# A state-space stage with folded taps and four heads at once, between two attention stages

## The chip, the cores and the metric

The kernel runs on 8 cores of one Trainium2 chip. Each core computes two of the sixteen batch rows, all alike, without talking to the others. The metric is the time of one execution in microseconds, that of the slowest core.

## What is computed

x has the shape (16, 256, 128) in fp32. Four blocks are added to it one after the other, each on a normalised x:

```python
x = x + L0_attn(layernorm(x))   # latent attention, 16 heads of 8
x = x + L0_ffn(layernorm(x))    # 6 layers: local attention (16 heads, window 32) + gated feed-forward
x = x + L1_attn(layernorm(x))   # state-space block, below
x = x + L1_ffn(layernorm(x))    # 2 layers: local attention (8 heads, window 64) + gated feed-forward
```

The state-space block, cut to what matters (4 heads of 64 channels, state 64, chunks of 64):

```python
z, xBC, dt = split(u @ in_proj_w.T)
dt = softplus(dt + dt_bias)
xBC = silu(sum_k(shift(xBC, 3 - k) * conv_w[:, k]) + conv_b)   # four taps along time
x, Bm, Cm = split(xBC);  X = x * dt;  A = -exp(A_log) * dt
y = C B' * exp(segsum(A)) X  +  C init_states * exp(cumsum(A))  +  D * x
y = y * silu(z)
y = y * rsqrt(mean(y * y) + eps) * norm_w
return y @ out_proj_w.T
```

## The kernel before

It is written engine by engine, each instruction stream in a fixed order, with semaphores between them. A core holds its two sequences (m = 0, 1) of 256 tokens, four tiles of 128 tokens. After the latent attention comes stage `lb` (the 6 layers; a block is one layer of one sequence, so 12 blocks of 2 tiles), then the state-space stage, then stage `ld` (2 layers, 4 blocks). A table of words, `ORDER`, sets in which order the steps of neighbouring blocks stand on each engine: `Q` is a projection into a bank `proj`, `R` turns rotated heads, `S` scores, `P` turned probabilities, `V` values, `O` turned output, `W` the output projection into `acc`, `N` and `B` the LayerNorm's turns, `F` and `D` the feed-forward. A prime says how many blocks back the step belongs. On VectorE `r` sums squares and rotates, on ScalarE `q` squares, on GpSimd `a` adds the rotated halves, `i` is the inverse root of the norms in 14 linked small instructions, `m` multiplies by it.

The state-space stage stands between `lb` and `ld` as straight code over all four tiles at once. `finish()` and `layer_norm()` normalise x (VectorE L853 to L860, GpSimd L544, L545 for the root) and TensorE turns it back. TensorE projects x, B and C in channel layout, ScalarE copies them out (L801), VectorE applies three taps to each of four groups (L1091), ScalarE a Silu (L817). Softplus is an Exp and a Ln on ScalarE (L793, L794). GpSimd builds eight times three masked products of 128x128 for the decays (L621, L622), TensorE sums them head by head into the banks `turn` (`segments(n)`), ScalarE takes the Exp (L811), VectorE multiplies by the scores (L1123) and TensorE forms y in token layout, is then given the normalised y turned (L1578) and the output projection. In every pause of this stage and at the start of `ld`, `keep_busy(n, bank)` puts n matmuls of 128 columns on TensorE whose result nobody reads. The loads of the tables and weights of `ld` are started when `lb` has ended (`sp.wait_ge(s.m_x, 1)`), GpSimd then multiplies its tables (L556, `tables`). At the end both sequences are added to x, turned in one go, copied by ScalarE and stored in one transfer.

Of the kernel before, what the change touches and what calls it, by code (L numbers as in the profile page):

```python
# [5 lines left out]
ALU = mybir.AluOpType  # L6
# [6 lines left out]
P = 128  # L13
# [9 lines left out]
NF = 3  # L23
# [24 lines left out]
    "lb": {  # L48
        "pe": """
            P0.1' V0.0' R1.0' Q0.0 Q0.1 R1.1' V0.1' R1.2' R1.3' Q0.2 S1.0' O0.0' O0.1' S1.1' Q0.3 W0.0' P1.0'  # L50
            Q0.4 V1.0' P1.1' Q0.5 V1.1' Q1.0 O1.0' O1.1' R0.0 W1.0' Q1.1 N0.0' R0.1 Q1.2 R0.2 R0.3 Q1.3 B0.0'
            S0.0 F0.0' F0.1' S0.1 F0.2' Q1.4 D0.0' D0.1' Q1.5 P0.0 D0.2'""",
        "act": """
            e0.1' p0.0' v1.0' p0.1' v1.1' r1.0' q0.0 r1.1' q0.1 r1.2' r1.3' q0.2 o0.0' o0.1' q0.3 e1.0' p1.0'
            e1.1' p1.1' v0.0 q1.0 o1.0' o1.1' v0.1 q1.1 r0.0 r0.1 q1.2 r0.2 r0.3 q1.3 n0.0' w0.0 g0.0' g0.1'
            g0.2' e0.0""",
        "dve": """
            n0.0' n0.1' r0.0 n0.2' n0.3' r0.1 r0.2 m1.0' m1.1' r0.3 n1.0' n1.1' n1.2' n1.3' r1.0 x0.0' l0.0'
            r1.1 k0.0' r1.2 r1.3 e0.0' e0.1' m0.0 e0.2' m0.1 y0.0'""",
        "pool": """  # L60
            i1.0' m1.0' a1.3' m1.1' t0.0' m1.2' m1.3' a0.0 a0.1 a0.2 i0.0 m0.0 m0.1 a0.3 m0.2 m0.3 s0.0' a1.0
            a1.1 a1.2""",
    },
    "ld": {
        "pe": """
            Q0.0'' P0.0''' R1.1''' V0.0''' S1.0''' P0.1''' S1.1''' Q0.1'' V0.1''' P1.0''' Q0.2'' P1.1''' V1.0'''
            O0.0''' V1.1''' Q1.0'' O1.0''' W0.0''' W1.0''' Q1.1'' N0.0''' R0.0'' R0.1'' Q1.2'' S0.0'' B0.0'''
            S0.1'' F0.0''' F0.1''' F0.2''' D0.0''' D0.1''' D0.2''' R1.0''""",
        "act": """
            r1.0''' q0.0'' p0.0''' r1.1''' e0.1''' p0.1''' e1.0''' q0.1'' e1.1''' p1.0''' p1.1''' o0.0''' q1.0''  # L70
            o1.0''' v0.0'' q1.1'' r0.0'' r0.1'' w0.0''' n0.0''' g0.0''' v1.0'' g0.1''' g0.2''' e0.0''""",
        "dve": """
            m0.1''' r0.0'' n0.0''' m1.0''' m1.1''' n0.1''' r0.1'' n1.0''' n1.1''' r1.0'' x0.0''' l0.0''' k0.0'''
            r1.1'' e0.0''' m0.0'' e0.1''' e0.2''' y0.0'''""",
        "pool": """
            a1.0''' i1.0''' m1.0''' a1.1''' m1.1''' a0.0'' t0.0 i0.0'' a0.1'' m0.0'' m0.1'' s0.0'''""",
    },
}
LAG = {"lb": 3, "ld": 3}

# [1624 lines left out]
```

## Time and profile before

| | us |
|---|---|
| median of 3 runs | 729.17 (729.14 to 729.93) |
| the profiled execution | 730.79 |
| its span, slowest core (core 4) | 729.0 |
| spans of the eight cores | 723.3 to 729.0 |
| TensorE / VectorE / ScalarE / GpSimd busy | 663.9 / 499.6 / 398.1 / 415.9 |

The page gives the busy time of each engine over the whole span. The stages have different limits, so the page is only the start: the stretches and the timelines below are of the state-space stage (531.75 to 592.5 us) and of the stage behind it. Matmuls in fp32 show two records each, turns (transposes) one.

### The profile page before, as it was taken

The numbers are of one execution on the slowest core, as the hardware profiler recorded it, in microseconds if no ns is written. First come the engines' busy times: TensorE is split into PE (matmuls) and PEld (weight loads), VectorE is DVE, ScalarE is ACT, GpSimd is POOL, SyncE is SP. The second block draws the span as 40 slices with busy tenths as digits, with TensorE's granted clock in tenths as the row PEclk, the third lists the DMA queues.
The fourth block names the chain that finished last, engine by engine and source line by source line (L and its number), as shares of the span: only waits on it lengthen the run. The fifth ranks groups of instructions, "written<-read, shape, count | busy, mean of one in ns | idle before, by whom it ended". The sixth has DMA issues, their size and how long they took to land.

```text
span 729.0 us, 25211 instructions; the slowest of 8 cores (723.3 to 729.0 us)
## 1 busy us (share of the span) xinstructions
PE 663.9 (91%) x10430; PEld 483.1 (66%) x10438; DVE 499.6 (69%) x1063; ACT 398.1 (55%) x717; POOL 415.9 (57%) x767
## 2 busy tenths in 40 slices
PE   7898889999999999999999999998797977988976
PEld 5676647666767666767666666766667855666765
DVE  3676577878687868787878787875346554576652
ACT  2674265747475747575756574756346123556552
POOL 3000596868686868677877786775036047646530
PEclk9799999999999999999999999999999799999999
DMA  6300621122223322333232322111030030000000
GB/s 142 109 4 2 161 60 36 45 61 71 73 75 88 92 74 73 90 85 88 75 91 74 103 70 68 48 38 47 2 116 1 1 94 1 1 2 1 1 2 15
DMA packets 35217, 41.58 MB, mean 57 GB/s; under 512 B 6520, under 2 KB 19872, under 8 KB 35104
## 3 DMA queue, kind: packets, MB, share of 16 engines
q1 hardware_dynamic: 34672, 39.91, 20.2%
q8 instruction: 83, 1.36, 0.8%
q14 instruction: 30, 0.25, 0.1%
q10 hardware_dynamic: 432, 0.07, 0.1%
HBM read 22.13 MB, written 0.26 MB: 31 GB/s over the span
## 4 chain that ended last, share of the span: by engine, by line
PE 61%; POOL 14%; DVE 12%; issue 7%; ACT 5%; DMA 1%; DVEq 0%; POOLq 0%; ACTq 0%
PE proj L1153 16%; PE acc L1153 12%; PE sc L1153 11%; PE ops L1153 5%; PE turn L1153 5%; PE turn L1304 4%; POOL rcs L581 3%; POOL rcs L594 3%; PE turn L1354 2%; PE turn L1226 2%; PE turn L1405 2%; DVE a_nmax L896 2%; DVE ssq L947 1%; DVE rcs L953 1%; DVE rcs L954 1%
## 5 line engine op out<-in xcount | busy, mean ns | idle before, releaser
L1153 PE MATMUL proj<-wqkv,hT 128*128 128x512 f32 x336 | 175.5, 611 | 12.2 <-DVE rcs L954 8.5
L581 POOL TENSOR_TENSOR rcs<-rcs 128x512 f32<-128x512 f32 x112 | 142.2, 1275 | 55.4 <-DVE rcs L954 54.9
L690 ACT ACTIVATE region<-proj 128x512 f32<-128x512 f32 x112 | 66.9, 597 | 112.4 <-PE proj L1153 112.1
L594 POOL TENSOR_TENSOR rcs<-rcs,inv 128x512 f32<-128x512 f32 x112 | 115.0, 1045 | 2.5
L947 DVE TENSOR_REDUCE ssq<-region 128x8 f32<-128x512 f32 x112 | 75.8, 677 | 48.6 <-PE turn L1304 26.9
L1304 PE MATMUL turn<-ident,rcs 128*128 128x128 f32 x448 | 66.9, 280 | 10.5 <-POOL rcs L594 6.9
L953 DVE TENSOR_TENSOR rcs<-proj,rots 128x512 f32<-128x512 f32 x112 | 76.3, 681 | 0.0
L954 DVE TENSOR_TENSOR rcs<-proj,rots 128x512 f32<-128x512 f32 x112 | 76.2, 681 | 0.0
L1153 PEld LDWEIGHTS proj<-wqkv,hT 128*128 128x128 f32 x336 | 53.3, 190 | 29.8 <-DVE rcs L954 11.7
L1304 PEld LDWEIGHTS turn<-ident,rcs 128*128 128x128 f32 x448 | 50.8, 143 | 31.0 <-POOL rcs L594 17.0
L1153 PE MATMUL sc<-kT,region 64*32 64x64 f32 (+2 forms) x3392 | 59.4, 225 | 5.1 <-issue 4.9
L635 ACT ACTIVATE pbuf<-turn 128x512 f32<-128x512 f32 x68 | 40.6, 598 | 38.8 <-PE turn L1354 26.8
L1153 PEld LDWEIGHTS sc<-kT,region 64*32 64x32 f32 (+1 forms) x3392 | 51.6, 108 | 14.9 <-issue 13.7
L1153 PEld LDWEIGHTS acc<-oT,wo 128*128 128x128 f32 x448 | 53.4, 192 | 8.0 <-issue 6.8
L1153 PE MATMUL acc<-oT,wo 128*128 128x128 f32 x448 | 55.9, 277 | 1.9 <-issue 1.2
L1153 PEld LDWEIGHTS ops<-v_win,pbuf 64*32 64x32 f32 (+1 forms) x1216 | 37.0, 107 | 25.0 <-ACT pbuf L635 20.7
L1153 PE MATMUL turn<-xnT,w 128*128 128x256 f32 (+1 forms) x192 | 48.9, 391 | 3.5 <-DVE region L1027 2.0
L635 ACT ACTIVATE oT<-turn 128x512 f32<-128x512 f32 x68 | 38.0, 596 | 22.2 <-PE turn L1405 19.4
L1153 PE MATMUL ops<-v_tile,pbuf 64*32 64x65 f32 (+1 forms) x576 | 47.8, 227 | 0.9 <-ACT pbuf L635 0.9
L1153 PE MATMUL ops<-v_win,pbuf 64*32 64x65 f32 (+1 forms) x1216 | 46.0, 224 | 2.4 <-DVE o_tok L996 1.7
L723 ACT ACTIVATE pbuf<-pbuf 128x512 f32<-128x512 f32 x64 | 40.1, 628 | 7.1 <-DVE pbuf L967 3.9
L544 POOL TENSOR_SCALAR rstd<-ln_mv 128x4 f32<-128x4 f32 x4 | 0.8, 198 | 73.1 <-DVE ln_mv L856 73.0
(209 smaller groups left out, 1426.4 us busy)
## 6 DMA issues: line engine op xcount, KB each, us to landing
v_win<-v_tile SPq DMA_DIRECT2D x96, 130.0 KB, 2.4
wqkv<-in_L0f_wqkv SPq DMA_DIRECT2D x36, 256.0 KB, 3.2
v_win<-v_tile SPq DMA_DIRECT2D x72, 65.0 KB, 2.1
wo<-in_L0f_wo SPq DMA_DIRECT2D x24, 128.0 KB, 3.7
w<-in_L0f_w SPq DMA_DIRECT2D x6, 341.0 KB
wqkv<-in_L1f_wqkv SPq DMA_DIRECT2D x6, 256.0 KB, 5.4
rows<-in_lb_rows SPq DMA_DIRECT2D x6, 128.0 KB, 4.0
w<-in_L0f_w SPq DMA_DIRECT2D x6, 128.0 KB
```

The source lines that it names most:

```text
L581: pool.tensor_tensor(rc[k % 4], rc[k % 4], rs[k % 4], ALU.add).then_inc(c.summed, 1)
L594: pool.tensor_tensor(v, v, f, ALU.mult).then_inc(c.roped, 1)
L635: return act.activation(out_, in_, ACT.Copy)
L690: act.activation(sq[k % 2], proj[(u * c.J + j) % 2][:], ACT.Square).then_inc(c.sq_ready, 1)
L723: act.activation(p, p, ACT.Exp).then_inc(c.p_ready, 1)
L896: dve.tensor_reduce(a_nmax[n % A_BANKS][:], a_sc[n % A_BANKS][:].rearrange("p (h k) -> p h k", h=2), AX_X, ALU.max, negate=True).then_inc( ...
L947: dve.tensor_reduce(ssq[:, u % 2, 8 * j:8 * j + 8], sq[k % 2].rearrange("p (h d) -> p h d", d=HD), AX_X, ALU.add).then_inc(c.sum_ready, 1)
L953: dve.tensor_tensor(rc[k % 4].rearrange("p (h r d) -> p h r d", r=2, d=HD // 2), q, tab[0], ALU.mult)
L954: dve.tensor_tensor(rs[k % 4].rearrange("p (h r d) -> p h r d", r=2, d=HD // 2), q[:, :, ::-1, :], tab[1], ALU.mult).then_inc(c.rotated, 1)
L1153: return pe.matmul(o, l, r, start=start, stop=stop, skip_group_check=True)
L1226: last = pe.transpose(turn[n % 2][:, i * P:(i + 1) * P], prob[n % NP_][:, i * P:(i + 1) * P], ident[:])
L1304: last = pe.transpose(turn[j % 2][:, i * P:(i + 1) * P], rc[(u * QK + j) % 4][:, i * P:(i + 1) * P], ident[:])
```

## The change

The state-space stage is written as steps too, and all steps from the last block of `lb` (b11) over the two sequences of the state-space stage (m0, m1) to the four blocks of `ld` (d0 to d3) stand in one written order, `TURN`. In it the stages follow each other: m0 begins behind b11's last matmul, m1 is turned behind m0's last turn, and d0 starts behind m1. In each state-space step:

- The four taps are folded into the input projection: `m_wk` holds the projection times each tap (GpSimd makes it at the start of the kernel), and TensorE adds four shifted products and the bias in the bank. x comes out in token layout (`X`), B and C in channel layout (`C`). Silu is written as v (1 + tanh v) with halved weights.
- The decays of four heads come from one matmul of 512 columns per tile pair (`S`), from products with `upper` that VectorE makes (`a`), and one Exp each (`f`).
- y is added up in channel layout in one bank (`Y`): offset through the identity, D x, and twelve products with 64 channels as the stationary side. The output projection follows on the unscaled product, the root scales its result in the residual add (`u`). Sums of squares come from TensorE (`N`).
- `finish()` and all dummies of this stage and of the start of `ld` are gone. Tables, mask, rows and weights of `ld` are loaded during the last layer of `lb` and its tables are built on GpSimd within m0.
- The end is done per sequence: turn, one VectorE add, store. GpSimd adds x_all in the last two blocks of `lb` (`x`).
- In the latent attention 15 dummies are added.

```diff
+                if kind == "C":
+                    pe.wait_ge(s.m_w, 17)
+                    bank = claim("C", (s.m_bc, m + 1))
+                    for k in range(M_TAPS):
+                        mm(bank[:, 0:S], m_wk[:, k, M_INNER:NCONV], tap(k), start=(k == 0), stop=False)
+                    mm(bank[:, 0:S], m_cb[:, M_INNER:NCONV], upper[0:1, 0:S], start=False).then_inc(s.m_dtf, 1)
+                if kind == "X":
+                    bank = claim("X", (s.m_xs, 2 * m + 1))
+                    for t in range(TS):
+                        o = bank[:, t * M_INNER:(t + 1) * M_INNER]
+                        for k in range(M_TAPS):
+                            mm(o, tap(k, t, P), m_wk[:, k, 0:M_INNER], start=(k == 0), stop=False)
+                        last = mm(o, upper[0:1, 0:P], m_cb[:, 0:M_INNER], start=False)
+                    last.then_inc(s.m_xf, 1)
...
+                if kind == "S":
+                    pe.wait_ge(s.m_decay, TS * m + min(i + 1, TS))
+                    bank = claim("S", (s.m_L, 3 * m + i + 1), j=i)
+                    if i < TS:
+                        last = mm(bank[:], strict[:], m_aU[m][i])
+                    else:
+                        mm(bank[:], strict[:], m_a[:, m, 0, :].rearrange("p (h o) -> p h o", o=1).to_broadcast([P, M_HEADS, P]), stop=False)
+                        last = mm(bank[:], ONE, m_aU[m][1], start=False)
...
+                    pe.wait_ge(s.m_M, 3 * m + i + 1)
+                    ku, qu = ((0, 0), (1, 1), (0, 1))[i]
+                    for h in range(M_HEADS):
+                        r = HD * (h % 2)
+                        lo = S * (h // 2) + P * qu
+                        last = mm(bank[r:r + HD, lo:lo + P], m_xdt[m][:, ku, HD * h:HD * (h + 1)], m_M[m][:, i, P * h:P * (h + 1)],
+                                  start=False, stop=(i != 1))
...
+            pe.wait_ge(s.a_lqk_st, 2)
+            keep_busy(4, ops)
             pe.wait_ge(s.a_lqk_st, 3)
+            keep_busy(2, ops)
             pe.wait_ge(s.a_qm_st, A_SUB)
...
                 if m >= 1:
                     a_values(m - 1)
+                else:
+                    keep_busy(5, ops)
+                    pe.wait_ge(s.a_less, 1)
+                    keep_busy(4, ops)
...
-            keep_busy(6, proj[1])
-            pe.wait_ge(s.m_g, T)
-            keep_busy(4, proj[1])
-            pe.wait_ge(s.m_ssr, T)
-            keep_busy(5, proj[1])
-            pe.wait_ge(s.rstd_ready, 4)
-            keep_busy(3, proj[1])
-            pe.wait_ge(s.m_yn, T)
...
-                    if u == 0 and j >= 2:
+                    if c is lb and u == 0 and j >= 2:
                         keep_busy(4, ops)
```

How the change moves TensorE's instructions, in two places. First the end of the stage's first part. Before, on TensorE, from the last product of y of both sequences to the turns of the normalised y:

```order
L1153 MATMUL acc<-region,pbuf1 128x64 x2
L1153 MATMUL proj1<-ident 128x128 [waits s_m_L_st]
L1153 MATMUL proj1<-ident 128x128 x5
L1153 MATMUL proj1<-ident 128x128 [waits s_m_g]
L1153 MATMUL proj1<-ident 128x128 x3
L1153 MATMUL proj1<-ident 128x128 [waits s_m_ssr]
L1153 MATMUL proj1<-ident 128x128 x4
L1153 MATMUL proj1<-ident 128x128 [waits s_rstd_ready]
L1578 MATMUL turn0<-ident,region 128x128 [waits s_m_yn]
```

After, on TensorE, from the last products of y of sequence 0 (`proj0<-wqkv,rcs`) over its output projection, its sums of squares and its turn to the first steps of sequence 1 (banks `acc` and `ops`):

```order
L1319 MATMUL proj0<-wqkv,rcs 64x128 [waits s_m_M]
L1319 MATMUL proj1<-m_wout,rcs 128x128 [waits s_m_sz,s_m_g]
L1319 MATMUL proj0<-upper,rcs 128x1 [waits s_m_g,s_m_gg]
L1323 MATMUL proj0<-ident,ln_h 128x128 [waits s_m_ms,s_m_normed]
L1323 MATMUL acc<-ident,xnT 128x128 [waits lb_xi_ready,s_m_normed,s_m_xn]
L1319 MATMUL ops<-m_win,m_xn 128x4 [waits s_m_normed,s_m_xn]
L1319 MATMUL acc<-m_xn,region 128x256 [waits s_m_xn,s_m_w]
L1319 MATMUL acc<-upper,m_cb 128x256
L1319 MATMUL ops<-region,m_xn 128x256 [waits s_m_nv]
```

The dummies between the waits are gone, and no step of sequence 1 stands between the waits of sequence 0's tail. Second the start of stage `ld`. Before, on TensorE, from its first projection (`proj<-wqkv,hT`) to the first scores (`sc0`); `ops<-ident` are dummies, L1304 turns heads:

```order
L1153 MATMUL proj0<-wqkv,hT 128x512 [waits ld_h_bot,ld_h_top,ld_w_qkv0]
L1153 MATMUL proj1<-wqkv,hT 128x512
L1153 MATMUL ops<-ident 128x128 x4
L1153 MATMUL proj0<-wqkv,hT 128x512 [waits ld_rotated]
L1153 MATMUL proj1<-wqkv,hT 128x512 [waits ld_h_bot,ld_rotated,ld_h_top,ld_w_qkv0]
L1153 MATMUL proj0<-wqkv,hT 128x512 [waits ld_v_stored]
L1153 MATMUL ops<-ident 128x128 x8
L1304 MATMUL turn0<-ident,rcs 128x128 [waits ld_roped]
L1304 MATMUL turn1<-ident,rcs 128x128 [waits ld_roped]
L1153 MATMUL proj1<-wqkv,hT 128x512 [waits ld_rotated]
L1153 MATMUL sc0<-mask,identb 128x512 [waits ld_qk_stored]
```

After, the same place:

```order
L1319 MATMUL proj0<-wqkv,hT 128x512 [waits ld_h_bot,s_m_xi,ld_h_top,ld_w_qkv0]
L1319 MATMUL proj1<-wqkv,hT 128x512 [waits s_m_stats]
L1319 MATMUL proj0<-wqkv,hT 128x512 [waits ld_rotated]
L1319 MATMUL proj1<-wqkv,hT 128x512 [waits ld_h_bot,ld_rotated,ld_h_top,ld_w_qkv0]
L1319 MATMUL proj0<-wqkv,hT 128x512 [waits ld_v_stored]
L1319 MATMUL proj1<-wqkv,hT 128x512 [waits ld_rotated]
L1319 MATMUL proj0<-wqkv,hT 128x512 [waits ld_h_bot,ld_rotated,ld_h_top,ld_w_qkv0]
L1485 MATMUL turn0<-ident,rcs 128x128 [waits s_m_L,ld_roped]
L1319 MATMUL proj1<-wqkv,hT 128x512 [waits ld_v_stored]
L1485 MATMUL turn1<-ident,rcs 128x128 [waits s_m_L,ld_roped]
L1319 MATMUL sc0<-mask,identb 128x512 [waits s_m_ecum,ld_qk_stored]
```

The sixth projection of block d0 stands ahead of the first turned heads now, and the seventh and eighth, the first two of block d1, around them; two more follow before the probabilities of d0 are turned.

## Rows read from the trace of the kernel before

**Rows 1.** The head of the page.
```profile
span 729.0 us, 25211 instructions; the slowest of 8 cores (723.3 to 729.0 us)
```
**Rows 2.** Stretches: length, each engine's busy us (instructions), TensorE's granted clock, DMA share, GB/s.
```profile
531.75:592.50 60.75, 53.86 (x330) 45.26 (x329) 33.69 (x77) 22.90 (x44) 21.22 (x36) 0.89 0.14 36
592.50:616.50 24.00, 16.82 (x101) 10.43 (x104) 12.36 (x22) 8.72 (x16) 16.62 (x37) 0.93 0.26 70
...
644.65:673.10 28.45, 26.01 (x244) 18.58 (x246) 19.71 (x42) 16.82 (x30) 16.36 (x38) 1.00 0.01 1
```
**Rows 3.** Chain that ended last, end of stage `lb`: start us, us, what.
```profile
522.46 0.51 DVE ln_st L1009 x2
...
523.63 0.74 POOL ff_rstd L599
524.40 0.74 DVE ln_h L1019 x2
525.18 0.45 PE acc L1157 x2
...
531.01 0.71 PE acc L1153 x2
```
**Rows 4.** Timeline of TensorE: start us, us, engine, line, operation, out<-in, shape, records.
```profile
539.47 1.05 PE L1153 MATMUL acc<-m_win,xnT 128*128 128x4 f32 x8
...
542.27 1.93 PE L1153 MATMUL sc<-xnT,m_win 128*64 128x512 f32 x4
...
565.30 1.13 PE L1153 MATMUL sc<-m_init,region 64*128 64x256 f32 x4
...
571.18 2.07 PE L1153 MATMUL sc<-m_init,region 64*128 64x256 f32 x4
...
25.50 2.15 PE L1153 MATMUL ops<-oT,rcs 128*32 128x128 f32 x64
```
**Rows 5.** Timeline of VectorE in the state-space stage, the taps and a product.
```profile
544.02 9.88 DVE L1091 SCALAR_TENSOR_TENSOR region<-oT,m_cw,region 128x512 f32<-128x512 f32 x12 [0.40 <-ACT region L801]
559.09 0.69 DVE L1097 TENSOR_TENSOR region<-sc,m_dt 128x512 f32<-128x512 f32 x1 [5.19 <-PE sc L1532]
```
**Rows 6.** Timeline of ScalarE, the softplus.
```profile
541.18 0.22 ACT L793 ACTIVATE m_e<-m_nv 128x16 f32<-128x16 f32 x1 [1.77 <-DVE m_nv L1075]
541.42 1.28 ACT L794 ACT_TABLE_LOAD   x1
542.71 0.22 ACT L794 ACTIVATE m_e<-m_e 128x16 f32<-128x16 f32 x1
```
**Rows 7.** Stretches of 1.5 us in the state-space stage, the granted clock behind POOL's column.
```profile
553.50:555.00 1.50, 1.14 (x9) 0.95 (x9) 0.40 (x1) 0.39 (x1) 1.50 (x4) 1.00 0.00 0
555.00:556.50 1.50, 1.50 (x7) 1.50 (x8) 0.00 (x0) 1.47 (x3) 1.50 (x5) 0.51 0.00 0
...
558.00:559.50 1.50, 1.49 (x12) 1.25 (x10) 0.41 (x1) 1.50 (x4) 0.10 (x1) 0.85 0.00 0
...
568.50:570.00 1.50, 1.47 (x8) 1.47 (x8) 0.45 (x1) 0.00 (x0) 0.00 (x0) 0.56 0.00 0
...
577.50:579.00 1.50, 1.50 (x9) 1.50 (x9) 0.22 (x1) 0.91 (x4) 0.20 (x1) 0.53 0.00 0
```
**Rows 8.** The same in the latent attention, the first and last with a lowered clock.
```profile
15.00:16.50 1.50, 0.76 (x10) 0.63 (x12) 1.50 (x6) 0.00 (x0) 0.00 (x0) 0.74 0.76 88
...
25.50:27.00 1.50, 1.50 (x52) 1.47 (x52) 1.36 (x3) 0.64 (x2) 0.00 (x0) 0.85 0.00 0
```
**Rows 9.** Timelines of GpSimd and of TensorE at the start of stage `ld`.
```profile
595.36 1.27 POOL L556 TENSOR_TENSOR rots<-rot,rows 128x512 f32<-128x512 f32 x1 [5.10 <-DMA rows<-in_ld_rows]
...
612.27 0.66 PE L1304 MATMUL turn<-ident,rcs 128*128 128x128 f32 x4 [2.56 <-POOL rcs L594]
```
**Rows 10.** Chain that ended last, the end of the kernel.
```profile
723.63 0.50 DVE xi_all L1042
...
725.65 0.60 ACT xin L635
```

More of the change, by code:

```diff
@@ L64 @@
[L64 to L77, printed above, removed]
-}
@@ L383, in build @@
+        m_scores = [wo[:, m, 4:7, :].rearrange("p i n -> p (i n)") for m in range(B)]
         out_sb = xin
@@ L846, in _ @@
+            for n in range(lb.N):
+                for word in steps(ORDER["act"], n, lb.N):
+                    lb_step(*word)
+            for stage, kind, b, t, i in moves(TURN["act"]):
+                if stage == "m":
+                    state_space(kind, b, i)
+                else:
+                    {"b": lb_step, "d": ld_step}[stage](kind, b, TS * b + t, i)
+            act.wait_ge(s.out_done, 16 * B)
         @block.vector
@@ new lines, in end @@
+            def end(m):
+                dve.wait_ge(s.m_t, B + m + 1)
+                rows_ = slice(TS * m, TS * (m + 1))
+                dve.tensor_tensor(out_sb[:, rows_, :], turn[m][:, 0:S].rearrange("p (t d) -> p t d", t=TS), m_tok[:, rows_, :],
+                                  ALU.add).then_inc(s.fin_st, 1)
+            for n in range(B):
+                dve.tensor_scalar(hT[0:64, n, PAD:PAD + S], seq(xi_all, n)[0:64, :], 1.0, None, ALU.mult).then_inc(lb.h_top, 1)
+            masks(lb, s.lb_c)
@@ new lines, in _ @@
+            lb_step, ld_step = layers(lb), layers(ld)
+            for n in range(lb.N):
+                for word in steps(ORDER["dve"], n, lb.N):
+                    lb_step(*word)
+            for stage, kind, b, t, i in moves(TURN["dve"]):
+                if stage == "m":
+                    state_space(kind, b, i)
+                elif kind == "M":
+                    masks(ld, s.ld_c)
+                elif kind == "z":
+                    end(b % B)
+                else:
+                    {"b": lb_step, "d": ld_step}[stage](kind, b, TS * b + t, i)
@@ new lines, in end @@
+            def end(m):
+                pe.wait_ge(ld.xi_ready, ld.N - B + m + 1)
+                take_turn(m, s.fin_st, m + 1)
+                turn_tiles(turn[m], lambda t: seq(xi_all, m)[:, t * P:(t + 1) * P], TS).then_inc(s.m_t, 1)
+            pe.wait_ge(s.identb_ready, 1)
+            lb_step, ld_step = layers(lb), layers(ld)
+            for n in range(lb.N):
+                for word in steps(ORDER["pe"], n, lb.N):
+                    lb_step(*word)
+            for stage, kind, b, t, i in moves(TURN["pe"]):
+                if stage == "m":
+                    state_space(kind, b, i)
+                elif kind == "Z":
+                    end(b % B)
+                else:
+                    {"b": lb_step, "d": ld_step}[stage](kind, b, TS * b + t, i)
```

963 lines of the change are left out of this document (550 added, 413 removed).

## The prediction

> **What bounds the kernel now.** I read first the page's head: the slowest core's span is 729.0 us [rows 1], the profiled execution took 730.79 us, so 1.8 us lie around the span; the median of the three timed runs is 729.17, 1.6 below that execution. I make the sum against the execution and then carry the difference over to the median. Second, the busy time by stretch [rows 2]: the reader is to see three parts. The state-space stage, from the last feed-forward matmul of the first attention stage to the first projection of the second, lasts 60.75 us (531.75 to 592.5), with VectorE busy 33.7, ScalarE 22.9, GpSimd 21.2: no engine is full, it is a chain. TensorE's 53.9 busy us there count the 63 dummy matmuls that the code puts there to keep it busy, so they say little. Then 24 us of start of the second attention stage (TensorE 16.8 busy, dummies included), then three blocks of 28.4 us in which TensorE is busy 26.0: that part is bound by TensorE. Third, the chain of waits and the timelines [rows 3 to 6] give me the durations of single steps, and fourth, narrow stretches show the granted clock [rows 7, 8], which matters because the change takes the dummies away.
>
> **Part A, the state-space stage at the full clock.** The change removes the shared LayerNorm over four tiles, the taps on VectorE (12 instructions, 9.88 us [rows 5]), the 24 GpSimd products for the decays, and the turning back of the output. It adds, per sequence, 15 matmuls of 256 columns and runs sequence 0 to its end before sequence 1 is turned (the two orders above). So the stage is twice one chain. I add it up from 531.75.
>
> Unit prices. An fp32 matmul of 512 columns: two of them took 1.93 us, 0.24 of it the drain of the last, so 0.85 each back to back; 256 columns 0.43, 128 columns 0.21 [rows 4]. Where only four columns move, four took 1.05, so 0.20 each. Matmuls into different column groups overlap: 32 matmuls of 128 columns in 32-column groups took 2.15 us instead of 6.8 [rows 4]. VectorE on 128x512 takes 0.69 [rows 5], ScalarE 0.60 [rows 10]. From statistics to the start of normalising two tiles 1.94 us, normalising 0.74, turning them 0.45, one root instruction 0.74 [rows 3].
>
> Head of sequence 0: turn beside the last residual add (to 532.3), statistics and root 1.9, normalise 0.75, turn 0.5, store with its hand-over 0.5: 536.0, that is 4.3 us.
> Middle: TensorE has dt 0.4, B and C 5 x 0.43, x 10 x 0.43, two segment sums 1.7: 8.5 us without a pause, if the decays are there. They are: Exp and Ln with two table loads of 1.28 [rows 6] end about 3.0 after the head, the decay products 1.8 later, while the segment sums start at 6.8. Then cumulative sums 6 x 0.21, initial states 0.85, wait for the Exp 0.1, scores 0.65, wait for the offset product 0.3, third segment sum 1.7, its drain and Exp before the bank is free 0.95, gate 0.85, then identity and D terms 1.7, twelve matmuls in two column groups 12 x 0.21 / 2 = 1.3, drain 0.2. Sum 18.4.
> Tail: product with the gate 0.7, output projection 0.95, sum of squares 1.0, its scaling 0.25, root 0.8, residual 0.85, statistics 0.85, root 1.05, normalise 0.7, turn 0.45: 7.6. Sequence 1's own root stands behind sequence 0's on GpSimd and its normalising behind sequence 0's on VectorE, so its head costs 1.6 more rather than 4.3. Sum: 4.3 + 18.4 + 7.6 + 1.6 + 18.4 + 7.6 = 57.9, so the first projection of the second stage starts at 589.7 instead of 592.5: **-2.8 us**. That is a small gain for so large a rewrite: the 9.9 us of taps on VectorE and the GpSimd products are paid back with 13 us of tap matmuls on the path and with the tail twice.
> Bounds of A: if the two column groups don't overlap here, +2.6; if the waits on banks that I placed are half as long, -1.5.
>
> A rule of the Trainium skill speaks against the change here (ScalarE: Activation LUTs, What ACT_TABLE_LOAD costs): each switch of table costs the load and a drain of about 1.38 us behind it. By that page, which is an estimate from its figure, sequence 0's tanh of x would be 1.8 us later and the sum 1.8 higher. The row in this trace has 1.31 us between the end of Exp and the start of Ln, the load of 1.28 in it [rows 6]; I go by the row.
>
> **Part B, the clock in the stage.** Before, where TensorE had been busy 1.14 of 1.5 us and less in the stretches ahead, the clock fell to half at 555.0; it fell again at 568.5, and stayed there until 579 [rows 7]: 10 us at 1.2 GHz while the matmuls were small. At half clock the four records of the initial states took 2.07 us instead of 1.13 [rows 4]. After, nothing keeps TensorE busy in the heads and tails: 1.4 us of work in the 4.3 us of head 0, and 2.9 in the 9.2 us between the middles. What TensorE meets next is dense (8.5 us), so I expect half clock at its start and recovery, as in the first fall, which lasted 3.5 us (555.0 to 558.5). Head 0 is short, so it may not fall: 0.6 x 1.7 = 1.0. Between the middles it surely falls and some of tail and head run slowly too: 0.8 + 2.5. Sum **+4.3 us**, bounds 1.7 (one short fall) and 7.8 (two long ones with both middles' matmuls slow).
>
> **Part C, the start of the second stage.** Its tables, mask and weights are loaded and built earlier. Before, GpSimd built a table at 595.36 for 1.27 us ahead of its first sum [rows 9]; the rotated input came only shortly ahead of that, so I take -0.3 (bounds 0 and -1.3). Hidden anyway were the weights. The dummies are gone there too: after the second tail the first projection runs at half clock. One projection of 0.85 more, and a quarter of a microsecond in the drains: **+1.1 - 0.3 = +0.8**, bounds -1.3 and +3 (the turned heads and scores slow too).
>
> **Part D, the order in the second stage.** Four projections of the next block now stand ahead of the turned heads of the first block. Before, TensorE stood idle there, 2.56 us in front of one group of transposes alone [rows 9], for GpSimd's inverse root. Three of them fit: 3 x 0.86 = -2.6. Later blocks: 28.45 - 26.01 = 2.44 us idle each [rows 2]; the new order puts score and transpose work between the last W2 matmul and the next projection, which waited for the residual. I take 0.9 for two blocks, -1.8. Together **-4.4 us**; bounds 0 (VectorE and GpSimd set the start, so nothing is won) and -7.
>
> **Part E, the end.** Before: add 0.5, second add over both sequences, turn of four tiles, ScalarE copy, to 726.3 [rows 10], then the store. After: only sequence 1's two tiles, the second add folded into the last VectorE step. From 723.6 the add of 0.7 goes and turn and copy shrink by 0.3: **-1.0 us**, bounds -0.8 and -1.4. The layer add to x_all moved to GpSimd (one 256-column sum per sequence), beside the feed-forward: nothing while GpSimd waits there, 0.7 if not.
>
> **Part F, the first attention.** Fifteen dummies are added, six of them ahead of the first scores. The clock was at half from 15.3 us to 25.7 [rows 8]. The six cost 0.6 at full clock and up to 1.8 at half; a clock kept up gives back half of 4.1 us of scores and transposes. I take **-0.6**, bounds -1.6 and +1.2. GpSimd's folding of taps into the projection runs while GpSimd is idle.
>
> Sum: -2.8 + 4.3 + 0.8 - 4.4 - 1.0 - 0.6 = -3.7 us. Against the profiled execution 727.1; against the median 729.17, **725.5 us**.
>
> **The rivals.** *Slower, by the clock.* The place is the dense part behind each head, and the start of the second stage. If each of the three falls lasts as long as two of the short ones, 7 us, it costs 3.5 each, with 0.8 for tail and head: 11.3 instead of my 5.4, and the time is 731.4. For it: the 10 us fall at 568.5. Against it: that one had small matmuls behind it, and here come full ones. It decides once the clock costs over 9.1 us in all. *No difference, since the second stage doesn't get shorter.* GpSimd has two serial inverse roots at the start, and if they and VectorE set when the heads come, the projections ahead only fill idle time that comes back later. D is then 0: 729.9. *Much faster.* The clock falls only once (1.7 instead of 5.4) and the order removes most of the idle time (-7 instead of -4.4): 719.2. *The rule on table loads above* would give 727.3; I hold it for unlikely, 3 in 100, as the row contradicts it, and it lies in my range.
>
> **How the numbers follow.** Forecast 0.46, slow clock 0.21, no gain in the second stage 0.18, much faster 0.12, table loads 0.03. What a measurement of this kernel can tell from no change is about 0.2%, 1.5 us, so faster is under 727.7 and slower over 730.6. The forecast's own spread is about 3 us, so four fifths of it lie under 727.7; with much faster and table loads that makes 0.52 faster. Same: a fifth of the forecast's rest and most of the no-gain case, 0.22. Slower: the slow clock and the tail of the no-gain case, 0.26. Range 719.0 to 732.5: below it lies half of the much faster case, above it the slow clock with column groups that don't overlap.
>
> **What would show each step.** A: the first projection of the second stage within 61 us of the last W2 matmul, the tap matmuls of x about 4.3 us in a row, sequence 1's taps some 27 us behind sequence 0's. B: the granted clock at 0.5 at the start of the second taps, back within 7 us. C and D: the second block's first projections ahead of the first transposes, and blocks of 27.5 instead of 28.4 us. E: one microsecond from the last residual to the last add. F: no fall, or one of under 4 us, between 15 and 26 us. The prediction is wrong if the middle shows pauses of TensorE that I haven't placed (a bank that comes free late), or if the second stage's blocks keep their 28.4 us.

## The result, and the profile after

The changed kernel takes 745.41 us (median of four runs, 744.26 to 746.96) where the kernel before, run beside it, takes 729.17 (median of three): **2.1% slower**, estimated ratio 1.0211, 95% interval 1.0183 to 1.0239. The forecast was 725.5, the range ended at 732.5. Executions in which the chip gave one die a lower clock than the other are left out of every comparison below.

The profiled execution took 744.26 us, the shortest of the four; its slowest core is core 0. The head of the page:

```profile
span 742.4 us, 25040 instructions; the slowest of 8 cores (734.4 to 742.4 us)
```

Every block has a mark that is easy to find in the timelines of both kernels: the start of VectorE's normalising behind the second LayerNorm (L1019 before, L1144 after). I call it N, N0 for the first block of `lb` and N11 for its last, N12 to N15 for the four blocks of `ld`. With the end of the last W2 product and the start of `ld`'s first projection they cut the span into pieces. Means over the eight cores, in us:

| piece | before | after | difference |
|---|---|---|---|
| start to N0 (latent attention, first block) | 128.5 | 127.1 | -1.4 |
| N0 to N10 (ten blocks of `lb`) | 359.2 | 360.1 | +0.9 |
| N10 to N11 (`lb`'s last block, in the new order) | 33.7 | 40.4 | **+6.7** |
| N11 to the last W2 product | 7.3 | 7.8 | +0.5 |
| W2 to `ld`'s first projection (state-space stage) | 60.7 | 68.5 | **+7.8** |
| first projection to N12 | 40.7 | 39.9 | -0.8 |
| N12 to N15 | 83.2 | 83.3 | +0.1 |
| N15 to the end | 12.7 | 11.1 | -1.6 |
| mean span | 726.0 | 738.2 | +12.2 |

Two pieces, 14.5 us together, are more than the whole loss, one of them in a block whose steps the prediction had not costed at all.

The same stretches as in [rows 2], core 0 (length, busy us of TensorE, its weight loads, VectorE, ScalarE, GpSimd, granted clock, DMA share, GB/s):

```profile
537.05:608.30 71.25, 55.09 (x249) 37.75 (x248) 26.59 (x69) 18.26 (x30) 14.70 (x19) 0.82 0.07 13
608.30:632.30 24.00, 18.40 (x82) 8.14 (x82) 15.39 (x26) 9.74 (x18) 16.74 (x38) 0.84 0.00 1
648.06:676.17 28.11, 26.28 (x250) 18.29 (x247) 19.44 (x41) 17.46 (x29) 15.33 (x38) 1.00 0.01 1
```

VectorE and GpSimd have less to do in the stage, 26.6 and 14.7 us instead of 33.7 and 21.2, as the change wants. TensorE's granted clock is 0.82 there instead of 0.89, and the stage is longer. A block of `ld` is 28.1 instead of 28.4 us.

Where the clock was, in the stage and (last two rows) in the latent attention, where [rows 8] had 0.74 and 0.85:

```profile
539.00:542.00 3.00, 1.53 (x9) 1.32 (x9) 0.73 (x2) 1.32 (x2) 0.34 (x1) 0.84 0.02 5
542.00:545.00 3.00, 3.00 (x8) 2.46 (x9) 0.97 (x6) 2.75 (x5) 0.00 (x0) 0.50 0.00 0
...
548.00:551.00 3.00, 3.00 (x8) 1.99 (x7) 0.18 (x1) 0.00 (x0) 0.66 (x1) 0.50 0.27 17
551.00:554.00 3.00, 3.00 (x12) 1.75 (x11) 0.00 (x0) 0.00 (x0) 0.00 (x0) 0.96 0.97 199
...
572.00:575.00 3.00, 1.14 (x4) 0.58 (x4) 1.56 (x6) 0.38 (x1) 2.92 (x6) 0.50 0.00 0
...
584.00:587.00 3.00, 3.00 (x10) 1.82 (x10) 0.00 (x0) 0.00 (x0) 0.00 (x0) 0.77 0.00 0
...
15.00:16.50 1.50, 1.34 (x15) 1.15 (x17) 1.50 (x5) 0.00 (x0) 1.50 (x3) 1.00 1.06 274
25.50:27.00 1.50, 1.23 (x10) 0.84 (x9) 1.50 (x3) 1.50 (x5) 0.00 (x0) 1.00 0.11 45
```

TensorE is busy without a gap from 542 on, and the clock still stays at 1.2 GHz until 551. The cores differ. In stretches of half a microsecond, the clock is below 0.8 in the first head for 3.5 us on cores 2, 5 and 7, for 7 on 1, 3 and 6, for 10.5 on 0 and 4; between the two sequences for 10.5 us on cores 3 and 6, 13.5 to 14 on the others; at the start of `ld` for 10 to 10.5 on all. The stage is 71.3 us long where the sum of the first two is most (24.5 us, cores 0 and 4) and 66.3 where the second is shortest (cores 3 and 6). The sum alone does not give the length: cores 2, 5 and 7 have the same 17 to 17.5 us as 3 and 6, and take 68.1, so it also counts which matmuls stand under the slow clock. The timeline of TensorE shows what that costs: the same eight records of tap products, first at half clock, then at full clock; then the second sequence's, and `ld`'s projections at half and at full clock.

```profile
541.97 3.76 PE L1319 MATMUL proj<-m_xn,region 128*128 128x256 f32 x8
...
551.49 1.99 PE L1319 MATMUL proj<-region,m_xn 128*128 128x256 f32 x8
...
576.55 3.76 PE L1319 MATMUL acc<-m_xn,region 128*128 128x256 f32 x8
...
608.26 3.62 PE L1319 MATMUL proj<-wqkv,hT 128*128 128x512 f32 x4
...
618.30 1.98 PE L1319 MATMUL proj<-wqkv,hT 128*128 128x512 f32 x4 [1.78 <-ACT v_win L765]
```

In the last block of `lb` it is not the clock first. TensorE's timeline before, then after (in brackets the idle time ahead of a row and what ended it; "issue" is a pause for which the trace shows no wait):

```profile
502.28 0.85 PE L1153 MATMUL sc<-kT,region 64*32 64x64 f32 x64
503.06 1.09 PE L1405 MATMUL turn<-ident,o_tok 128*128 128x128 f32 x8
504.08 0.86 PE L1153 MATMUL sc<-kT,region 64*32 64x64 f32 x64
...
506.62 1.61 PE L1153 MATMUL acc<-oT,wo 128*128 128x128 f32 x13 [1.13 <-issue]
```

```profile
504.38 1.34 PE L1319 MATMUL sc<-kT,region 64*32 64x64 f32 x107
507.83 0.42 PE L1319 MATMUL sc<-kT,region 64*32 64x64 f32 x21 [2.11 <-issue]
510.44 1.11 PE L1538 MATMUL turn<-ident,pbuf 128*128 128x128 f32 x4 [2.20 <-ACT pbuf L851]
...
530.67 4.51 PE L1319 MATMUL turn<-xnT,w 128*128 128x256 f32 x12 [0.76 <-issue]
```

The new order puts the two groups of 64 small score products one behind the other. The second group is cut in two by a pause of 2.11 us, then TensorE waits 2.20 for the exponentials, and the transposes behind run at half clock (1.11 instead of 0.60 for four), as the W1 products do later (4.51 for twelve records; eight took 1.97 at full clock). Summed over the block and averaged over the cores, the issue pauses are 0.8 us before and 4.5 us after, the waits for ScalarE 2.2 and 3.2.

### The profile page after: what moved, and what is told of

Its sections match the earlier page's. It is cut to its first block, busy times and chain, and to the rows that moved or that the text cites. A ratio compares the mean times of both kernels' runs of the same rounds, so it can differ in the third digit from the quotient of the medians.

```text
span 742.4 us, 25040 instructions; the slowest of 8 cores (734.4 to 742.4 us)
## 1 busy us (share of the span) xinstructions
PE 669.3 (90%) x10352; PEld 475.2 (64%) x10352; DVE 493.5 (66%) x1059; ACT 392.8 (53%) x704; POOL 419.0 (56%) x758
## 4 chain that ended last, share of the span: by engine, by line
PE 66%; DVE 15%; POOL 7%; issue 6%; ACT 5%; DMA 0%; DVEq 0%; POOLq 0%; ACTq 0%
PE proj L1319 19%; PE sc L1319 11%; PE acc L1319 11%; PE ops L1319 6%; PE turn L1319 6%; PE turn L1485 4%; PE turn L1538 3%; DVE ssq L1070 2%; DVE rcs L1077 2%; DVE rcs L1076 2%; DVE a_nmax L1009 2%; POOL rcs L679 2%; POOL rcs L666 2%; PE turn L1592 2%; PE turn L1387 1%
## 5 line engine op out<-in xcount | busy, mean ns | idle before, releaser
L1319 PE MATMUL proj<-wqkv,hT 128*128 128x512 f32 x336 | 177.6, 619 | 11.5 <-DVE rcs L1077 9.6
L1485 PEld LDWEIGHTS turn<-ident,rcs 128*128 128x128 f32 x448 | 50.4, 143 | 29.5 <-issue 13.9
L1319 PEld LDWEIGHTS ops<-v_win,pbuf 64*32 64x32 f32 (+1 forms) x1216 | 37.5, 108 | 28.2 <-ACT pbuf L765 20.4
L1319 PE MATMUL turn<-xnT,w 128*128 128x256 f32 (+1 forms) x192 | 50.4, 401 | 3.9 <-issue 2.3
L851 ACT ACTIVATE pbuf<-pbuf 128x512 f32<-128x512 f32 x64 | 40.1, 628 | 17.2 <-DVE pbuf L1090 9.9
L1319 PEld LDWEIGHTS turn<-xnT,w 128*128 128x128 f32 (+1 forms) x192 | 32.7, 183 | 13.6 <-issue 6.6
```

The lines of the kernel that those rows point to most:

```text
L851: act.activation(p, p, ACT.Exp).then_inc(c.p_ready, 1)
L1319: return pe.matmul(o, l, r, start=start, stop=stop, skip_group_check=True)
L1485: last = pe.transpose(turn[j % 2][:, i * P:(i + 1) * P], rc[(u * QK + j) % 4][:, i * P:(i + 1) * P], ident[:])
```

## The experiments

"Block" is N10 to N11, "stage" is W2 to the first projection, "start of ld" is the first projection to N12, all means over the cores of the profiled execution; the ratio is to the kernel before on the same chip (its medians there lie between 729.3 and 730.0 us), with its 95% interval.

| kernel | block | stage | start of ld | mean span | time | ratio |
|---|---|---|---|---|---|---|
| before | 33.7 | 60.7 | 40.7 | 726.0 | 729.5 | 1 |
| after | 40.4 | 68.5 | 39.9 | 738.2 | 745.4 | 1.0211 (1.0183 to 1.0239) |
| e1 late loads | 37.4 | 68.9 | 39.9 | 734.7 | 740.7 | 1.0149 (1.0125 to 1.0173) |
| e2 old order | 35.1 | 69.9 | 40.2 | 734.5 | 738.3 | 1.0115 (1.0094 to 1.0135) |
| e3 many idle matmuls | 40.3 | 68.4 | 39.0 | 737.1 | 741.9, 743.1 | no interval |
| e4 before, without them | 33.7 | 64.9 | 42.0 | 731.4 | 735.3 | 1.0075 (1.0046 to 1.0103) |
| e5 = e1 and e2 | 35.1 | 69.7 | 40.0 | 733.9 | 738.5 | 1.0113 (1.0093 to 1.0133) |
| e6 fewer idle matmuls | 39.3 | 61.8 | 39.0 | 729.5 | 737.4 | 1.0088 (1.0055 to 1.0121) |
| e7 = e5 and e6 | 34.9 | 61.8 | 39.6 | 725.7 | 730.5 | 1.0014 (0.9992 to 1.0037) |
| e8 = e7, heads overlapped | 35.0 | 56.4 | 39.4 | 720.1 | 726.1 | **0.9940 (0.9920 to 0.9960)** |
| e9 before, latent part only | 34.8 | 60.7 | 40.3 | 725.9 | 730.2 | 1.0013 (1.0003 to 1.0022) |
| e10 = e8, first projections earlier | 35.2 | 51.2 | 46.4 | 722.1 | 727.1 | 0.9964 (0.9942 to 0.9986) |
| e11 = e10, GpSimd's order | 35.1 | 51.7 | 46.6 | 722.0 | 727.4 | 0.9975 (0.9958 to 0.9992) |
| e12 after, without latent part | 37.3 | 68.9 | 39.8 | 737.8 | 743.9 | 1.0207 (1.0180 to 1.0235) |
| e13 = e8, without latent part | 34.1 | 56.0 | 40.1 | 721.7 | 726.5 | 0.9960 (0.9940 to 0.9979) |

### The last block of lb: loads or order?

Beside and behind the value windows of its last tiles the changed kernel now loads `ld`'s weights, 1.3 MB of them between 495 and 530 us. The first theory was that these hold up the windows.

```diff
-                    if u // T == c.LAYERS - 1:
-                        load_next(c.LAYERS - 1, u % T)
-                sp.wait_ge(c.proj_full, c.N * TS * c.J)
+                sp.wait_ge(c.xi_ready, c.N)
+                for k in range(T):
+                    load_next(c.LAYERS - 1, k)
                 next_qkv(1, (0, 1, 2))
```

(The rotary table and the mask stay in the last block.)

> The changed kernel with the loads of stage ld (its layer 0 and 1 weights and its rows) issued only once lb has ended, behind its last value windows; ld's rotary table and mask stay where the kernel before had them. In the trace of the changed kernel the last block of lb took 40.4 us (mean of the cores, from one block's second layer norm to the next) where 33.7 stood before. Theory L (the loads share the DMA engines with the value windows and with TensorE's instruction fetch): the block falls to 34 to 36 and the time to about 740. Rival O (it is the new order of the block's steps): the block stays at 40 and the time within 1 us of 745.4. Should the weights then be late for ld, its first projection would wait; the stage between is 70 us long, so neither expects that.

The block fell by 3.0 us, to 37.4, not to 34 to 36. The issue pauses in it fell from 4.5 to 2.9 us, so the loads do lengthen them. The other half:

```diff
-        P0.1@b11 R1.0@b11 V0.0@b11 ... S1.0@b11 S1.1@b11 P1.0@b11 P1.1@b11 V1.0@b11 ...
+        P0.1@b11 V0.0@b11 R1.0@b11 ... S1.0@b11 O0.0@b11 O0.1@b11 S1.1@b11 W0.0@b11 P1.0@b11 V1.0@b11 ...
```

> The changed kernel with the last block of lb in the order that the kernel before had on TensorE and ScalarE; the loads stay early. Theory O (the order moves scores and value stores so that the values wait for their windows): the block falls from 40.4 to about 34, the time to about 739. Theory L (the loads): it stays at 38 to 40. If both share it, each alone gives some 3 us.

35.1 us: the order gives back 5.3 of the 6.7 us, with the loads still early. Both together:

> The changed kernel with both edits of the first two runs: ld's loads after lb, and lb's last block in the kernel before's order. Alone they took the block from 40.4 us to 37.4 and 35.1, where 33.7 stood before. If the two causes are separate they give at most 6.7 together and the block is back at 33.7 to 34, the time at 736 to 738; if both act on the same wait, the block is 35 and the time 738, that of the order alone.

35.1 again, with the same 1.9 us of pauses. So the two act on the same pauses: early loads cost 3 us under the new order and nothing under the old one. The first theory was wrong as a cause and right as an aggravation.

### The clock in the stage

```diff
                 if kind == "L":
+                    keep_busy(5, S_BANK[m])
+                    pe.wait_ge(s.m_ms, m + 1)
+                    keep_busy(6, S_BANK[m])
+                    pe.wait_ge(s.m_root, 3 * m + 2)
+                    ...
                     pe.wait_ge(s.m_normed, 2 * m + 2)
```

> The changed kernel with idle matmuls put where TensorE waits in the state-space stage: 3+17+4 in the first sequence's head, 28 in each tail, 3+4+4 in the second's head, 5 ahead of each of ld's first six projections. Clock theory: the trace had the clock at 0.50 from 541 to 551, from 572 to 585 and from 606 to 616; 16 of the 36 tap matmuls and 8 of the projections ran at double length in each, some 4.5 + 5.5 + 3 us. The stretch from lb's last to ld's first layer norm falls from 116.2 to 103 to 106, the time to 733 to 736. Rival (the stage is bound by its waits and the clock only fills them): it falls by less than 4 us.

The clock was at 1.0 through the whole stage, the time from the dt projection to the end of the taps shrank from 13.0 to 8.1 us in the first sequence and from 12.8 to 8.1 in the second (core 0), and yet the stage is as long as before. By its numbers the rival would have won; the trace says something else. TensorE, the first sequence's tail:

```profile
546.96 1.99 PE L1319 MATMUL proj<-region,m_xn 128*128 128x256 f32 x8
...
566.90 6.50 PE L1319 MATMUL turn<-ident 128*128 128x128 f32 x56
573.23 0.38 PE L1323 MATMUL proj<-ident,ln_h 128*128 128x128 f32 x2
```

I had put 28 idle matmuls where the wait was 4.4 us. Each is two records and takes 0.23 us at full clock, so they last 6.4 and hold the turn back themselves. Against e6 below, TensorE's rows give 1.8 us in each tail, 1.9 in the first head and 1.1 ahead of `ld`'s first projection, 6.6 in all and as much as the clock gave. With about half as many:

> The changed kernel with idle matmuls again, but fewer: in e3_busy 28 of them took 6.36 us in a tail whose wait was 4.4 us long, 17 took 4.0 us where 3.0 were waited, and the start of ld had six times 5. Here 13 stand in the first head, 15 in each tail, 1 or 2 elsewhere, 2 ahead of each of ld's third to sixth projection. Clock theory: the clock stays at 1.0 and the stretch from the last W2 product to ld's first projection falls from 68.5 us to 58 to 61, the time from 745.4 to 736 to 738. Rival (what bounds the stage is the chain through the other engines): the stretch stays above 65.

The stage fell from 68.5 to 61.8 us, the start of `ld` from 39.9 to 39.0. The stage is a little above the 58 to 61 that were expected, and far from the rival's 65. The clock theory stands, at **6.7 us** in the stage, the same on all eight cores of e6 (61.8 us, clock 1.00), and 0.9 behind it. There the clock still fell on two cores of e6; on the other six the start of `ld` is 38.5 us. This run also shows the stage at full clock, core 1:

```profile
533.28:595.25 61.97, 57.22 (x346) 43.01 (x345) 26.55 (x69) 18.24 (x30) 14.68 (x19) 1.00 0.06 15
```

```profile
533.78 3.08 PE L1319 MATMUL proj<-ident 128*128 128x128 f32 x22
...
538.28 1.97 PE L1319 MATMUL proj<-m_xn,region 128*128 128x256 f32 x8
540.18 0.69 PE L1319 MATMUL proj<-upper,m_cb 1*128 1x256 f32 x2
540.81 1.99 PE L1319 MATMUL proj<-region,m_xn 128*128 128x256 f32 x8
...
567.80 1.98 PE L1319 MATMUL acc<-m_xn,region 128*128 128x256 f32 x8
```

The counterpart in the kernel before, its 63 idle matmuls taken out:

```diff
             layers(lb)
+            quiet.append(1)          # keep_busy returns at once from here
 ...
             keep_busy(6, ops)
+            quiet.clear()
             layers(ld)
```

> The kernel before with its 63 idle matmuls between lb and ld taken out, nothing else. Clock theory: its projections, convolution inputs and decays then run at half clock for some 10 us after each of the long waits, as in the changed kernel, so that it loses 6 to 12 us (736 to 742). Rival (its stage recovers within 3 us of work): a loss under 3 us.

It loses 0.75%, 4.2 us in the stage and 1.3 behind it, between the two theories: a little under the 6 of the clock theory, well over the 3 of its rival. The new stage loses 6.7 us without such cover, the old one 4.2, though the mean granted clock of the stage falls by 0.16 in both (from 1.00 in e6 to 0.84, from 0.90 to 0.74). That the new stage's matmuls are denser would fit; no run shows it apart.

### All mended, and a version that beats both

> All three edits: ld's loads late, lb's last block in the old order, the fewer idle matmuls. If the terms add, the block is 34 us, the stage 59 to 61, and the time 727 to 730: about the kernel before, as the new stage is then as long as the old one. If they don't add, 731 or more.

The terms add: block 34.9, stage 61.8, ratio 1.0014 with 1 inside the interval. With its side losses mended, the rewritten stage is no faster than the old one: it is 61.8 us long at a granted clock of 1.00, where the old one takes 60.7 at 0.90.

What is left to win is the second sequence's head, 29.5 us behind the first one's in e6 (34.6 in the changed kernel), though it uses other banks and other buffers:

```diff
-        ... S0.2@m0 Z0.0@m0 ... P0.0@m0 N0.0@m0 L0.0@m0 B0.0@m1 D0.0@m1 C0.0@m1 X0.0@m1 S0.0@m1 ...
+        ... S0.2@m0 B0.0@m1 Z0.0@m0 ... P0.0@m0 N0.0@m0 D0.0@m1 C0.0@m1 X0.0@m1 L0.0@m0 S0.0@m1 ...
```

On VectorE `l0.0@m1 k0.0@m1` moved behind `b0.0@m0` and `v0.0@m1` behind `r0.0@m0`, on GpSimd `s0.0@m1` behind `e0.0@m0`, on ScalarE the two stores of sequence 1 likewise; the counts of four semaphores follow the new order. The idle matmuls of the first tail are left out too, since projections stand in its place.

> As e7_all, and the second sequence's head moved into the first one's work: its norm and its turn behind the first's dt, its dt, C and X projections right behind the first one's last product, ahead of the first one's turn back. Theory: the second sequence then starts its dt projection at the end of the first's N (569.0 in the trace of the changed kernel) and not 6.7 us later (575.7), and the stage falls by 5 to 7 us, the time to 721 to 724. Rival: VectorE and GpSimd, which serve the first one's tail there, hold up the second one's decays, and less than 2 us are won.

```profile
556.47 0.95 PE L1278 MATMUL proj<-upper,rcs 128*128 128x1 f32 x8
557.28 0.47 PE L1278 MATMUL sc<-ident 128*128 128x128 f32 x2
557.59 0.51 PE L1278 MATMUL ops<-m_win,m_xn 128*128 128x4 f32 x4
557.95 3.65 PE L1278 MATMUL acc<-m_xn,region 128*128 128x256 f32 x8
...
567.25 0.44 PE L1282 MATMUL proj<-ident,ln_h 128*128 128x128 f32 x2
```

The second dt projection now starts 0.2 us after the end of the first sequence's sum of squares, and the first one's turn back stands behind 9 us of tap products instead of behind a wait. The stage is 56.4 us, 5.4 less than in e7, as expected; the time, 726.1 (median of three), is above the 721 to 724 that were expected, but 0.6% below the kernel before, and the interval ends below 1. And there is more in it: on this core the clock fell once more, at 557.95 (3.65 us for the eight records). So it did on four of the eight cores, and their stage is 57.3 us long, that of the others 55.6.

The next step in the same direction won nothing:

> As e8_overlap, and ld's first two projections, with the store, squares and rotation that follow the first, between the second sequence's last product and its turn back; 8 instead of 15 idle matmuls there. Theory: the first projection starts some 4 us earlier behind the last W2 product (52 instead of 56.4), and 2 to 3 us of that reach the first layer norm of ld. Rival: the rotation of 1.9 us on VectorE stands ahead of the norm of the second sequence and gives it all back: 726.

The first projection did start 5 us earlier, but the start of `ld` grew by 7.0 us, so N12 came 1.8 us later. The rival was right that nothing is won; that it is the rotation on VectorE was not tested apart. The last look at the block's order:

> As e10_overlap2, with lb's last block on GpSimd too in the kernel before's order. The block is 35.1 us in every run with the old order on TensorE and ScalarE, and 33.7 in the kernel before. If GpSimd's order makes that difference, it falls by 1 us or more; if it is a pause in TensorE's own stream (0.8 us at 13.6 in each core, not there before), it stays at 35.

Nothing changed (35.1): GpSimd's order is not what keeps the block at 35 us.

### The idle matmuls of the latent attention, and what they do 100 us later

> The kernel before with only the 15 idle matmuls of the latent attention (and the wait on the second store ahead of the first of them). In the changed kernel the first layer norm of lb came at 127.1 us where 128.5 stood before (mean of the cores), and 360.1 instead of 359.2 us lay between that and its eleventh. Theory F: the clock stays at 1.0 and 1.0 to 1.4 us are won, the time is 728 to 729. Rival: they are given back in lb, and the time is within 0.3 us. Beside it, 30 more TensorE instructions stand ahead of lb: if the pauses of TensorE that nothing in the trace explains hang on where a stretch of small matmuls falls in its instruction stream, those of lb's last block (0.8 us, all at 19 to 20 us behind the block's start) move or change length; if on the order of the work alone, they stay.

N0 came 1.2 us earlier (127.3). And N1 did not: the block from N0 to N1 is 36.0 us on each core of the kernel before, 37.3 here and 37.3 in the changed kernel, and N10 to N11 is 34.8 instead of 33.7. TensorE in the second block, first the kernel before, then this one (core 0 of both):

```profile
146.98 0.86 PE L1153 MATMUL sc<-kT,region 64*32 64x64 f32 x64
147.77 1.12 PE L1153 MATMUL proj<-wqkv,hT 128*128 128x512 f32 x2
```

```profile
146.24 0.69 PE L1153 MATMUL sc<-kT,region 64*32 64x64 f32 x44
148.11 0.41 PE L1153 MATMUL sc<-kT,region 64*32 64x64 f32 x20 [1.18 <-issue]
```

A pause of 0.8 to 1.2 us has appeared on every core at 20.2 to 20.5 us behind N0, in the middle of a group of score products that ran through before. Nothing about this block was changed; only 30 more matmul records, with as many weight loads, stand ahead of it. It is not the moment either: N0 lies at 127.6 to 129.8 us in the kernel before, without the pause, and at 125.7 to 128.2 in the changed kernel, with it. Not all pauses grew. From N1 to N10 this kernel is 0.9 us shorter than the one before: its pauses there stand behind N5 and N7 (0.9 and 0.8 us), where those of the kernel before stand behind N1, N3 and N8 (0.6, 0.8 and 0.8). Ratio 1.0013: the gain is given back. The same shift in the changed kernel, taken away:

> The changed kernel without the 15 idle matmuls of the latent attention, so that TensorE's instructions of lb stand where they stood in the kernel before, only lb's last block in the new order. In e9_latent_only these 15 won 1.2 us ahead of lb and cost 1.3 in its second block and 1.1 in its last, as new or longer pauses. If the 4.5 us of pauses in the changed kernel's last block come from the new order alone, they stay here (block 40 us, time 744 to 746). If they come from where the instructions fall, the block is 36 or less and the time about 740. Either way the second block is back at 36.0.

Neither of the two: 37.3 us, with 1.3 us of pauses instead of 4.5 and the 128 scores in one run:

```profile
505.99 1.72 PE L1319 MATMUL sc<-kT,region 64*32 64x64 f32 x128
509.89 1.12 PE L1531 MATMUL turn<-ident,pbuf 128*128 128x128 f32 x4 [2.17 <-ACT pbuf L851]
```

So of the 6.7 us, 3.6 stay with the new order (the waits for ScalarE are 3.8 us instead of 2.2 in the block, and the clock is 0.86 to 0.95 in it instead of 1.00), and 3.1 hang on where its instructions now fall. The late loads of e1 took away the same 3.0, so these need both the shift and the early loads; a kernel with the new order and neither of them was not run. The time hardly followed, 743.9, since N0 was 2.1 us later, and the W1 and W2 products, the stage and the end took 1.1 more.

> e8_overlap without the 15 idle matmuls of the latent attention. Latent attention 1.2 us longer, the second block of lb 1.3 and the last one 1.1 us shorter, as e9_latent_only had it the other way round: 725 us, 1 us below e8_overlap. If the pauses come back at another place, 726 to 727.

N0 to N1 is 36.0 again and the block 34.1, but N0 comes 1.9 us later; 726.5 against 726.1 (ratios 0.9960 and 0.9940, intervals that overlap), no difference.

## Why the prediction was wrong

The sign was wrong: slower had been given 26 in 100. By its own parts, as differences of the mean spans:

**Not costed: the last block of `lb`, +6.7 us.** The prediction took the block in its new order as equal and put the weights that are now loaded there under "hidden anyway". This step is the largest of the miss: the forecast was -3.7 us, the mean of the cores is +12.2, and 6.7 of these 15.9 are here. e1, e2 and e12 show what it was: the new order, with longer waits for the exponentials and a lowered clock (3.6 us), and issue pauses, which the order, the early loads and the shift by part F's instructions make longer. The statement on the weights holds for the old order (e2 and e5 both 35.1), not for the new one (e1: 3.0 us).

**Part A, the stage at full clock: predicted -2.8, measured +1.1** (61.8 in e6 against 60.7; the idle matmuls of e6 may hold a little of it). The steps came in the planned order, and one unit price was off; 0.6 to 0.8 us of each middle stay unplaced. On core 1 of e6: head 4.6 (predicted 4.3), middle 20.2 and 20.4 (18.4 twice), tails 7.5 and 7.5 (7.6), second head 1.7 (1.6); sum 61.9. Of the 1.8 to 2.0 us per middle, 1.2 are the taps: five tap products were put at 5 x 0.43 = 2.15 us, and take 2.53 from one row to the next (538.28 to 540.81), since four products take 1.90 and the bias product over one row 0.63. The x taps take 5.2 us in a row where the text wanted 4.3, and sequence 1's come 29.5 us behind sequence 0's instead of 27. The column groups did overlap: 24 records in 1.53 us.

**Part B, the clock: predicted +4.3, measured +6.7**, inside its bounds of 1.7 and 7.8. The step that failed is the length of a fall: taken as 3.5 us like the first one in [rows 7], it was 3.5 to 10.5 us in the first head (mean 6.6), 10.5 to 14 between the sequences and 10 at the start of `ld`. Head 0, given 0.6 of a fall, fell on all eight cores. On core 0 the clock came back nearly 9 us behind the start of the second taps (576.55 to about 585.3), not within 7. The row of the kernel before with the 10 us fall at 568.5 [rows 7] stood in the text, as the reason for the rival, which put the clock in all at 11.3; measured are 6.7 + 0.9 = 7.6. So the rival's mechanism was nearer than the forecast's, though its price was too high, and neither decided the sign.

**Part C: predicted +1.1 for the clock and -0.3 for the earlier tables.** The clock cost 0.9 at the start of `ld` (39.9 against 39.0 in e6), or 1.3 against the six cores of e6 on which it did not fall (38.5). What the earlier tables gave is in part D's figure; no run shows it apart.

**Part D, the order in `ld`: predicted -4.4, measured about -1.7 at the start and +0.1 in the three blocks.** The waits did not go, they changed place. TensorE's waits between the first projection and N12, before (core 4) and in e6 (core 1), as total, times and longest:

```profile
PE turn L1304 <- POOL rcs L594: 3.5, 3, 2.6
PE proj L1153 <- ACT v_win L635: 1.8, 1, 1.8
PE proj L1153 <- DVE rcs L954: 1.7, 2, 1.0
```

```profile
PE proj L1319 <- DVE rcs L1077: 4.0, 3, 1.8
PE proj L1319 <- ACT v_win L765: 1.8, 1, 1.8
PE turn L1569 <- ACT pbuf L851: 1.0, 1, 1.0
```

The transposes no longer wait for GpSimd's roots, but the projections put ahead of them wait for VectorE to free their banks. The waits listed are even longer than before; the kernel before ran idle matmuls there, which the list does not count as waiting. The blocks are 28.1, 27.9 and 27.3 us where 28.4, 28.4 and 26.4 stood: two gain 0.8, and the third gives 0.9 back. This is the rival "no gain in the second stage", for the blocks entirely and for the start in part.

**Part E: predicted -1.0, measured -1.6** for everything behind N15. The chain that ended last, where [rows 10] had 2.6 us from the start of the last residual to the end of the turned copy:

```profile
738.71 0.49 DVE xi_all L1172
739.21 0.04 issue
739.25 0.45 PE turn L1323 x2
739.70 0.02 issue
739.73 0.43 DVE xin L1295
```

**Part F: predicted -0.6, measured -1.4 at N0 and 0 in the end.** The clock stayed at 1.0 from 15 to 26 us on all eight cores, as the text wanted. That 1.3 us are lost again in the second block and 1.1 in the last (e9), with 0.9 won between them, was foreseen by nothing.

**The rule on table loads** of the Trainium skill (ScalarE: Activation LUTs, What ACT_TABLE_LOAD costs) had 3 in 100 and would have made a middle 1.8 us longer. In e6 a middle is 1.8 to 2.0 us longer than planned, but 1.2 of that are the taps, seen row by row on TensorE without a wait. ScalarE's own rows (core 1) contradict the rule: the first function behind a load starts 0.01 us after the load's end.

```profile
540.67 1.28 ACT L925 ACT_TABLE_LOAD   x1
541.96 0.38 ACT L925 ACTIVATE region<-proj 128x256 f32<-128x256 f32 x1
```

Sum of the parts by their measured sizes: +6.7 (block) +0.5 (W1 at half clock) +1.1 +6.7 (stage) +0.9 -1.7 (start of `ld`) +0.1 -1.6 -1.4 +0.9 (ten blocks) = +12.2 us in the mean of the cores. The slowest core lost 13.4 (729.0 to 742.4): the last block is 38.5 to 42.8 us long on the different cores, and the stage 66.3 to 71.3. The medians of the executions lie 16.2 us apart; the profiled execution was the shortest of the changed kernel's and, at 730.79, longer than the three timed ones of the kernel before. In the forecast's terms, the 15.9 us between -3.7 and +12.2 are 6.7 + 0.5 (the block and W1), 3.9 (A), 2.8 (D), 2.4 (B), 0.9 (ten blocks) and 0.1 (C), less 0.6 (E) and 0.8 (F).

## What to carry to other kernels

Cost every stretch whose order a change rewrites, also where it is "the same work": here a reordered block beside the stage lost as much as the stage. Idle matmuls are a part of the old schedule with a price of their own (5.5 us in e4); when a rewrite drops them, size new ones from the measured wait (0.23 us each here) and shorter than it, since too many cost what the clock gives. And where a stage runs one sequence after the other with banks of its own for each, the gain lies in putting the second one's dense head into the first one's tail (5.4 us in e8), not in making each chain leaner.

## What the runs showed of the hardware

TensorE pauses for 0.3 to 2.9 us with nothing among the semaphores to wait for, and mostly inside or behind groups of 64 to 128 small products. Three things move or lengthen these pauses: 30 matmul records more or less far ahead (second block 0 or 1.0 us on all eight cores, e9 and e12), how densely the small groups stand (4.5 against 1.9 us, after and e2), and DMA loads running beside them (4.5 against 2.9 us, after and e1).

The traces hold one more thing that lies beside these pauses. A DMA queue of its own carries instructions; on the page it reads (packets, MB, share of the 16 engines):

```profile
q8 instruction: 83, 1.36, 0.8%
```

These are 83 transfers of 16 KB, one for every 258 of TensorE's 21,419 matmul and weight-load records (kernel before, core 0). Over all fifteen kernels and eight cores there are 539 issue pauses of more than 0.5 us between N0 and N11, and each of them ends 1.0 to 1.6 us after such a transfer has ended; a moment picked at random lies so in one case of ten. So TensorE waited there for its next instructions, as far as a coincidence without an exception can show it. It fits the three dependences: more records far ahead shift where a transfer's worth of records ends, and 128 small products with their weight loads, 256 records, run in 1.7 us (e12), while a transfer takes 1.1 us and the pause behind it ends some 1.4 us later. How the early loads lengthen the pauses stays open: the instruction transfers of the last block take 1.1 us with them and without (after and e1).

What was also not expected: on core 0 of the changed kernel a clock at 1.2 GHz for 10 us under dense 256-column products, after a wait of only 3.0 us at 537 to 540, and falls of such different length on cores that run the same program.
